# Expert stage with the up-product's weights held still and its result transposed; rows of the middle stage one step earlier

## The chip, the core and the metric

The kernel runs on one core of a Trainium2 chip. The metric is the device time of one launch in microseconds (us); of the kernel before, three runs gave a median of 3642.24 us (3637.07 to 3653.32).

## The reference

A small image tower on 128 images. Cut to what matters here, the last part routes each of N = 128 x 169 = 21632 tokens to 6 of 64 experts:

```python
topk_p, topk_i = jax.lax.top_k(softmax(x @ router_w.T + bias), 6)
topk_p = topk_p / (topk_p.sum(-1, keepdims=True) + 1e-9)
# tokens are packed by expert, at most C = N*6*2/64 of them for one expert; for the tokens xe of expert e:
h = silu(xe @ w_gate[e].T) * (xe @ w_up[e].T)     # 128 -> 64
y = h @ w_down[e].T                               # 64 -> 128
# each token gets the sum of its 6 results, weighted by topk_p, beside a shared expert's
```

Before it stand a tokenizer with an attention over 256 fixed neurons (the first stage), a product with fp8-rounded operands, a self-attention of each image's 169 tokens, and the router (the middle stage).

## The kernel before

Everything is float32 apart from a few bf16 operands. Each engine runs its own instruction stream; they meet by semaphores (named in the dictionary `n`). The program has four stretches.

**First stage** (function `front`, to about 640 us): the tokens of all images. The change does not touch it.

**Middle stage** (about 640 to 2126 us): two kinds of steps are braided by hand in `braid`. An image step ('b') takes 2 images: load `h1`, quantise (`norm_q`, `quant`), product (`ffn`, `ffn_out`), self-attention (`turn_x`, `scores`, `expo`, `mix`, `attn_out`), and stores the result to `h3d` in device memory. A row step ('r') takes 512 tokens back from `h3d` (`load_h3`, `stats_r`, `norm`), routes them (`turn_r`, `route`, `choose`, `count`, `place`) and computes the shared expert. Three image steps hold about as many tokens as two row steps; `place_of(r, late)` says at which position of the braid row step r begins. `LATE` = 6 is that position for row step 0 on PE, ACT and DVE; SyncE, which issues the loads, uses LATE - 1 = 5. There are 64 image steps and 43 row steps. Every row step ends on GpSimd (POOL) in `scatter`: 24 indirect DMAs, each sending 128 token rows to the places of one of their six experts in `xed`. A tiny memset (`pace`) stands between one indirect DMA and the next. The rows wait for them in 4 buffers (`xr`).

Ahead of the braid DVE computes some constants of the row steps (L1685 to L1697), with one small product of PE in between (`first_rows`).

**Tables** (about 2035 to 2080 us): which expert each block of 128 packed tokens belongs to (`texp`) and where it begins (`tin`).

**Expert stage** (to 3555 us on POOL): 270 groups (NQ) of TG = 4 blocks of 128 tokens, in a pipeline over the groups in which each engine goes through its parts in a written order; (lag, part) means that in step s the part works on group s - lag. SyncE loads the blocks (`load_rows`). PE runs (0, `turn_e`), (1, `up`), (3, `down`), (2, `turn_hh`). ACT runs (0, `copy_xe`), (1, `tanh_e`), (3, `copy_y`). DVE runs (1, `act_e`), (2, `copy_hT`), (0, `pick`). In `up` the four blocks' tokens are the stationary operand and the expert's 128 x 128 gate-and-up weights the moving one; the result has tokens in its rows, so `turn_hh` and `copy_hT` transpose the 64 hidden values before `down`. `copy_y` scales the results by the gate while it copies them to `yo` (ES = 4 buffers), and POOL's `spread` sends each block by an indirect DMA to its tokens' places in `ytk`, again with the `pace` memset in between. Both `up` and `down` read the expert's number into registers of PE (`entries`, L917). From step SUMS on, DVE also adds up the six results of tokens (`add_up`) beside it; after the last `spread` the remaining sums are taken (to the end at 3635 us).

Of the kernel before, what the change touches and what calls it, by code (L numbers as in the profile page):

```python
# [60 lines left out]
def after(eng, sem, value):  # L61

    if not isinstance(value, int) or value > 0:
        eng.wait_ge(sem, value)
# [59 lines left out]
def place_of(r, late):  # L124

    return late + 3 * (r // 2) + 2 * (r % 2)
# [771 lines left out]
def back(nc, io, sb0, sem, bank, wide, c, h1d, h3d, h4d, xed, ytk, out):  # L898
# [10 lines left out]
    def sb(name, shape, dt=F32):  # L909
        return sb0(name, shape, dt)  # L910
# [93 lines left out]
    xeT = sb("xeT", [128, 2, TG, 128])  # L1004
    the = sb("the", [128, 2, TG, F])
    ae = sb("ae", [128, TG, F])
    hh = sb("hh", [128, 2, TG, F])
    hT = sb("hT", [F, 2, TG, 128])
    yo = sb("yo", [128, ES, TG, D])
# [8 lines left out]
    for name in ("s_wt", "s_ws", "s_zr", "s_c", "s_c2", "s_h1",  # L1018
                 "mrs_r", "xq_r", "q_r", "xqb_r", "qt_done", "xqT_r", "ffn_done", "h2_r", "bnc",
                 "mvc_r", "sdb_r", "rb_r", "xn_r", "xt_done2", "xnT_r", "s_done", "e_r", "pv_done", "rzb_r", "h3_r",  # L1020
                 "bnd", "mvd_r", "sdc_r", "rc_r", "x4_r", "x4t_done", "x4T_r", "lo_done", "gate_done", "up_done", "lo_r", "top_r",
                 "rep_r", "mask_r", "nl_r", "cum_done", "slot_r", "valid_r", "dest0_r", "dest_r", "taken_r",
                 "dk_r", "zk_r", "idx_r", "which_r", "goal_r", "token_r", "ex_r", "d6_r", "e6_r", "s6_r", "den_r", "rden_r", "row_r",
                 "th_r", "sa_r", "hs_r", "sh_done", "h4_r",
                 "first_v", "first_p", "early_v", "early_p", "late_v", "late_p", "tab_ready", "tail_z", "paced",
                 "xet_done", "xeT_r", "geu_done", "the_r", "ae_r", "hh_r", "ht_done", "hT_r", "dn_done", "match_r", "found_r", "gi_r", "idxy_r", "yo_r",
                 "add1_r", "add2_r", "add3_r", "ot_r"):
        n[name] = sem(name)
# [25 lines left out]
    eH = (wide[0][:, 0:512], wide[0][:, 512:1024])  # L1054
    eO = (wide[1][:, 0:512], wide[1][:, 512:1024])
    SP, PE = mybir.EngineType.SP, mybir.EngineType.PE

    with nc.Block() as block:
# [45 lines left out]
        def _(sp):  # L1104
# [26 lines left out]
            def store_h4(g, slot, rnd):  # L1131
# [62 lines left out]
        def _(pe):  # L1194
# [99 lines left out]
            def up(q, slot, rnd):  # L1294

                experts = entries(PE, texp, TG * q, TG, NE - 1)
                pe.wait_ge(n["xeT_r"], q + 1)
                after(pe, n["hh_r"], q - 1)
                pe.nop(nofuse=True)
                for j, e in enumerate(experts):  # L1300
                    last = pe.matmul(eG[slot % 2][:, j * 128:(j + 1) * 128], xeT[:, slot % 2, j, :],  # L1301
                                     wgu[:, bass.ds(e, 1), :].rearrange("p o f -> p (o f)"), start=True, stop=True)
                last.then_inc(n["geu_done"], 1)

            def turn_hh(q, slot, rnd):
                pe.wait_ge(n["hh_r"], q + 1)
                after(pe, n["hT_r"], q - 1)
                pe.nop(nofuse=True)
                for j in range(TG):
                    last = pe.transpose(eH[slot % 2][0:F, j * 128:(j + 1) * 128], hh[:, slot % 2, j, :], ident[:, :])  # L1310
                last.then_inc(n["ht_done"], 1)

            def down(q, slot, rnd):
                experts = entries(PE, texp, TG * q, TG, NE - 1)
                pe.wait_ge(n["hT_r"], q + 1)
                after(pe, n["yo_r"], q - 1)
                pe.nop(nofuse=True)
                for j, e in enumerate(experts):
                    last = pe.matmul(eO[slot % 2][:, j * D:(j + 1) * D], hT[:, slot % 2, j, :],  # L1319
                                     wdt[:, bass.ds(e, 1), :].rearrange("p o f -> p (o f)"), start=True, stop=True)  # L1320
                last.then_inc(n["dn_done"], 1)
# [21 lines left out]
            def lists_late():  # L1343
# [9 lines left out]
                for part in range(3):  # L1353
# [3 lines left out]
                        .then_inc(n["late_p"], 1)  # L1357

            first_rows()
            braid(pe, *WHOLE, [('r', 1, halves(shared_up)), ('b', 0, turn_q), ('b', 0, ffn), ('b', 1, turn_x),  # L1360
                               ('b', 1, scores), ('r', 1, halves(count)), ('r', 1, halves(shared_down)), ('b', 1, mix),
                               ('r', 0, turn_r), ('r', 0, halves(route))], 0, GR)
            lists_early()
            lists_late()
            pe.wait_ge(n["tab_ready"], 2)
            pe.wait_ge(n["s_wt"], 32)
            pipeline(pe, 0, NQ, [(0, turn_e), (1, up), (3, down), (2, turn_hh)], ES)

        @block.scalar
        def _(a):  # L1370
# [85 lines left out]
            def copy_xe(q, slot, rnd):  # L1456
# [3 lines left out]
                    .then_inc(n["xeT_r"], 1)  # L1460

            def tanh_e(q, slot, rnd):
                a.wait_ge(n["geu_done"], q + 1)
                after(a, n["ae_r"], q - 1)
                a.activation(the[:, slot % 2, :, :], eG[slot % 2][:, :].rearrange("p (j f) -> p j f", j=TG)[:, :, 0:F],  # L1465
                             ACT.Tanh, scale=0.5).then_inc(n["the_r"], 1)

            def copy_y(q, slot, rnd):
# [4 lines left out]
                for j in range(TG):  # L1473
# [3 lines left out]

            braid(a, *WHOLE, [('r', 1, halves(tanh)), ('b', 0, norm_q), ('b', 1, root_x), ('r', 0, root_r), ('b', 0, copy_q),
                              ('b', 1, copy_x), ('r', 1, probs), ('b', 1, expo), ('r', 0, halves(copy_x4))], 0, GR)
            pipeline(a, 0, NQ, [(0, copy_xe), (1, tanh_e), (3, copy_y)], EI)  # L1480

        @block.vector
        def _(v):

            v.wait_ge(n["s_c"], 2)

# [197 lines left out]
            C = NE  # L1684
            link(v.tensor_copy(col[:, 12:13], eiota[:, 0:1]))  # L1685
            link(v.tensor_scalar(col[0:C, 5:6], col[0:C, 12:13], float(CR), None, ALU.mult))
            link(v.memset(col[C:C + 1, 12:13], 0.0))
            link(v.memset(col[C:C + 1, 2:3], 128.0 * 16384))
            link(v.memset(col[C:C + 1, 18:19], 128.0 * 16384))
            link(v.memset(col[C:C + 1, 8:9], float(ZR)))  # L1690
            link(v.memset(col[C:C + 1, 4:5], float(ZR)))
            link(v.tensor_copy(token[:, :], tokeni[:, :]))
            link(v.tensor_copy(jk[:, :, :].rearrange("p j k -> p (j k)"), jki[:, :]))
            link(v.tensor_scalar(col[0:C, 10:11], col[0:C, 5:6], 1.0, None, ALU.add))
            v.tensor_scalar(diag[:, :], ident[0:C, 0:C], col[0:C, 10:11], None, ALU.mult).then_inc(n["first_v"], 1)
            v.wait_ge(n["first_p"], 1)
            link(v.tensor_copy(first1[:, :], rB[:, 0:NE]))  # L1697

# [102 lines left out]

            def act_e(q, slot, rnd):
                half = slot % 2
                gu = eG[half][:, :].rearrange("p (j f) -> p j f", j=TG)
                v.wait_ge(n["the_r"], q + 1)
                after(v, n["hh_r"], q)
                v.scalar_tensor_tensor(ae[:, :, :], the[:, half, :, :], 1.0, gu[:, :, 0:F], ALU.add, ALU.mult)\  # L1807
                    .then_inc(n["ae_r"], 1)
                v.wait_ge(n["ae_r"], q + 1)
                after(v, n["ht_done"], q - 1)  # L1810
                v.tensor_tensor(hh[:, half, :, :], ae[:, :, :], gu[:, :, F:2 * F], ALU.mult).then_inc(n["hh_r"], 1)

            def copy_hT(q, slot, rnd):
                v.wait_ge(n["ht_done"], q + 1)
                after(v, n["dn_done"], q - 1)
                v.tensor_copy(hT[:, slot % 2, :, :].rearrange("p j d -> p (j d)"), eH[slot % 2][0:F, :])\  # L1816
                    .then_inc(n["hT_r"], 1)
# [26 lines left out]

            hidden = [(1, act_e), (2, copy_hT), (0, pick)]
            pipeline(v, 0, NQ, hidden, EI, end=SUMS - 1)
            weave(v, SUMS - 1, NQ + 2, NQ, hidden, EI, SUMS - 1, [(0, add_up)], NS)
            pipeline(v, 0, GR, [(0, add_up)], begin=NS)
# [58 lines left out]
```

## Time and profile before

| | |
|---|---|
| median of 3 runs | 3642.24 us |
| profiled execution: its own time | 3637.37 us |
| span from its first to its last instruction | 3635.5 us |
| busy: PE, weight loads, DVE, ACT, POOL | 71%, 52%, 62%, 44%, 76% of the span |
| mean granted TensorE clock | 0.739 |

The page of the profile gives each engine's busy share; the expert stage and the middle stage have different limits, so the shares of a stage are read from a table by windows, and the order of work inside a step from the timeline. PE is TensorE's matmuls, ACT is ScalarE, DVE is VectorE. A clock of 1.0 is 2.4 GHz, 0.5 is 1.2 GHz, and a mean between them tells the share of time at each.

### The profile page before, as it was taken

Reading aid. Unit: us, or ns where it says so; the run is one execution under the profiler, and the core shown is the slowest. Engines: PE = TensorE matmul, PEld = TensorE weight load, DVE = VectorE, ACT = ScalarE, POOL = GpSimd, SP = SyncE. Lnnn points to the kernel's source line nnn. Section 1 sums busy time; section 2 is a strip of 40 time slices with the busy share of each in tenths; the row PEclk is TensorE's granted clock in tenths of the full one; section 3 lists DMA queues with packets and bytes.
Section 4 is the critical chain, followed back from the end, with each engine's and each line's share of the span. In section 5 each row is a group of like instructions: output and inputs, shape, how many; then the busy total and the mean of one; then the engine's idle time right before and its main releaser. Section 6 shows DMA issues by size and latency. Waiting matters only on the chain. (4 is left out here: it accounts for less than half of the span.)

```text
span 3635.5 us, 70351 instructions
## 1 busy us (share of the span) xinstructions
PE 2571.4 (71%) x13821; PEld 1900.4 (52%) x13822; DVE 2243.2 (62%) x7707; ACT 1602.0 (44%) x4281; POOL 2756.3 (76%) x4607
## 2 busy tenths in 40 slices
PE   5998886577777777777775356766667778878760
PEld 4777775244344444444443245555556667667650
DVE  6999998466767766767766434444444444467645
ACT  5888886344444444444443033333333333333330
POOL 5777773038888888888888888888888888888880
PEclk8999998555656555656565579999998877777775
DMA  8777773313332323222222254334444333589838
GB/s 307 242 238 248 240 241 108 98 49 94 91 94 90 95 84 97 79 88 75 81 73 72 60 154 111 108 107 110 110 109 110 109 103 104 183 270 280 234 88 289
DMA packets 452407, 501.73 MB, mean 138 GB/s; under 512 B 68935, under 2 KB 406017, under 8 KB 440786
## 3 DMA queue, kind: packets, MB, share of 16 engines
q1 hardware_dynamic: 368066, 366.96, 34.1%
q0 software_dynamic: 83232, 126.60, 10.5%
q10 hardware_dynamic: 944, 6.63, 0.6%
q14 instruction: 142, 1.16, 0.1%
q8 instruction: 23, 0.38, 0.0%
HBM read 257.02 MB, written 264.08 MB: 143 GB/s over the span
## 5 line engine op out<-in xcount | busy, mean ns | idle before, releaser
L1080 POOL DMA_INDIRECT xed<-xr,idxs x1014 | 1001.2, 987 | 342.2 <-POOL pace L1085 178.1
L1092 POOL DMA_INDIRECT ytk<-yo,idxy x1080 | 1079.7, 1000 | 226.4 <-POOL pace L1098 205.0
L1474 ACT ACTIVATE yo<-wide,gi 128x128 f32<-128x128 f32 x1080 | 307.8, 368 | 916.4 <-DMA ytk<-yo,idxy 873.0
L1807 DVE SCALAR_TENSOR_TENSOR ae<-the,bank 128x256 f32<-128x256 f32 x270 | 113.6, 421 | 683.4 <-ACT the L1465 682.7
L1301 PE MATMUL bank<-wgu,xeT 128*128 x2160 | 367.0, 324 | 203.5 <-ACT xeT L1459 187.6
L1319 PE MATMUL wide<-wdt,hT 64*128 x2160 | 377.0, 325 | 148.4 <-DVE hT L1816 145.2
L1301 PEld LDWEIGHTS bank<-wgu,xeT 128*128 128x128 f32 x2160 | 324.9, 231 | 250.2 <-issue 249.6
L1319 PEld LDWEIGHTS wide<-wdt,hT 64*128 64x128 f32 x2160 | 318.8, 224 | 199.7 <-issue 196.2
L585 POOL TENSOR_TENSOR weff<-w,gam 128x384 f32<-128x384 f32 x338 | 305.2, 936 | 8.8 <-DMA tokb<-in_tokb 8.8
L1235 PE MATMUL wide<-xn,e 128*128 128x128 f32 (+3 forms) x1024 | 254.7, 370 | 35.0 <-ACT e L1391 35.0
L1291 PE MATMUL bank<-ident,xin 128*128 128x128 f32 x1080 | 198.5, 316 | 46.2 <-DMA xin<-xed 46.2
L1224 PE MATMUL bank<-xnT 128*128 128x169 f32 (+1 forms) x512 | 201.3, 521 | 41.9 <-ACT xnT L1381 41.9
L596 POOL TENSOR_TENSOR big<-big,scb 128x1024 f32<-128x1024 f32 (+1 forms) x43 | 103.9, 2417 | 162.9 <-ACT big L728 162.9
L1235 PEld LDWEIGHTS wide<-xn,e 128*128 128x128 f32 (+3 forms) x1024 | 146.3, 189 | 142.6 <-issue 75.6
L1310 PE MATMUL wide<-ident,hh 128*64 128x128 f32 x1080 | 202.2, 319 | 0.0
L617 PE MATMUL bank<-weff,xs 128*128 128x128 f32 x1690 | 198.5, 278 | 0.3 <-POOL weff L585 0.3
L617 PEld LDWEIGHTS bank<-weff,xs 128*128 128x128 f32 x1690 | 194.4, 194 | 1.9 <-issue 1.9
L1459 ACT ACTIVATE xeT<-bank 128x512 f32<-128x512 f32 x270 | 165.5, 613 | 64.3 <-PE bank L1291 64.2
L1816 DVE COPY hT<-wide 64x512 f32<-64x512 f32 x270 | 182.1, 674 | 13.2 <-PE wide L1310 12.8
L1291 PEld LDWEIGHTS bank<-ident,xin 128*128 128x128 f32 x1080 | 157.3, 167 | 50.9 <-issue 46.4
L1435 ACT ACTIVATE x4T<-wide 128x512 f32<-128x512 f32 (+1 forms) x43 | 25.4, 590 | 316.7 <-PE wide L1243 316.7
L1224 PEld LDWEIGHTS bank<-xnT 128*128 128x128 f32 (+1 forms) x512 | 89.6, 231 | 126.5 <-issue 110.0
(322 smaller groups left out, 5387.0 us busy)
## 6 DMA issues: line engine op xcount, KB each, us to landing
xin<-xed SPq DMA_DIRECT2D x1080, 74.0 KB
ytk<-zeros SPq DMA_DIRECT2D x42, 1536.0 KB, 9.6
yg<-ytk SPq DMA_DIRECT2D x42, 1536.0 KB
xs<-in_xcol SPq DMA_DIRECT2D x42, 1280.0 KB, 6.7
ytk<-yo,idxy POOLq DMA_INDIRECT x1080
xed<-xr,idxs POOLq DMA_INDIRECT x1014
H<-in_ximg SPq DMA_DIRECT2D x4, 2704.0 KB, 19.0
h1d<-H SPq DMA_DIRECT2D x42, 256.0 KB, 8.9
```

The source lines that it names most:

```text
L585: ins = p.tensor_tensor(weff[:, slot, j, k0:k1, :], w5[:, k0:k1, :], gam[:, bass.ds(TG * g + j, 1), k0:k1].rearrange("p o c -> p (o c)").u ...
L617: pe.matmul(psY[slot][:, j * D:(j + 1) * D], xs[:, slot, j, k, :], weff[:, slot, j, k, :], start=(j == 0 and k == 0), stop=False)
L1080: p.indirect_dma_start(xed[:, :], bass.IndirectOffsetOnAxis(ap=idxs[:, slot, j, k:k + 1], axis=0), xr[:, slot, j, :], None, bounds_check=Z ...
L1092: p.indirect_dma_start(ytk[:, :], bass.IndirectOffsetOnAxis(ap=idxy[:, slot, j:j + 1], axis=0), yo[:, slot % ES, j, :], None, bounds_check ...
L1224: last = pe.matmul(dst, xnT[:, i, 128 * h:128 * h + m], xnT[:, i, 0:T], start=True, stop=True)
L1235: last = pe.matmul(pP[0:m, 256 * i + D * h:256 * i + D * h + D], e[0:m2, i, 128 * h:128 * h + m], xn[0:m2, slot, 2 * i + h2_, :], start=(h ...
L1291: last = pe.transpose(eT_[slot % 2][:, j * 128:(j + 1) * 128], xin[:, slot, j, 0:D], ident[:, :])
L1301: last = pe.matmul(eG[slot % 2][:, j * 128:(j + 1) * 128], xeT[:, slot % 2, j, :], wgu[:, bass.ds(e, 1), :].rearrange("p o f -> p (o f)"), ...
L1310: last = pe.transpose(eH[slot % 2][0:F, j * 128:(j + 1) * 128], hh[:, slot % 2, j, :], ident[:, :])
L1319: last = pe.matmul(eO[slot % 2][:, j * D:(j + 1) * D], hT[:, slot % 2, j, :], wdt[:, bass.ds(e, 1), :].rearrange("p o f -> p (o f)"), star ...
L1474: last = a.activation(yo[:, slot % ES, j, :], eO[slot % 2][:, j * D:(j + 1) * D], ACT.Copy, scale=gi[:, slot, j, 0:1])
L1816: v.tensor_copy(hT[:, slot % 2, :, :].rearrange("p j d -> p (j d)"), eH[slot % 2][0:F, :])\
```

## The change

In the expert stage `up` makes the expert's weights the stationary operand and the tokens the moving one, so its result comes out transposed: 64 gate values and 64 up values in the partitions, tokens along the row. `turn_hh` and `copy_hT` fall away. The stationary operand is no longer read from `wgu` by PE: ACT copies the four blocks' weights to a buffer `wst` in a new part `copy_w`, the last of ACT's step, for which it reads the four experts' numbers into its own registers. `tanh_e` and `act_e` work on 64 partitions x 512 values instead of 128 x 256. `down`, `copy_y` and DVE's end of the pipeline come one step sooner (lag 2).

In the middle stage LATE goes from 6 to 5 for PE, ACT and DVE; SyncE keeps its places. The constants of the row steps move from ahead of the braid to behind its third position (FILLED = 3), with `first_rows` behind PE's third position.

```diff
-    LATE = 6
-    WHOLE = (0, place_of(GA, LATE) + 1, LATE)
+    LATE = 5
+    FILLED = 3
+    WHOLE = (FILLED, place_of(GA, LATE) + 1, LATE)
...
-            braid(sp, 0, place_of(GR + 2, LATE - 1) + 1, LATE - 1,
+            braid(sp, 0, place_of(GR + 2, LATE) + 1, LATE,
...
             def up(q, slot, rnd):
-                experts = entries(PE, texp, TG * q, TG, NE - 1)
+                pe.wait_ge(n["w_r"], q + 1)
                 pe.wait_ge(n["xeT_r"], q + 1)
                 after(pe, n["hh_r"], q - 1)
-                pe.nop(nofuse=True)
-                for j, e in enumerate(experts):
-                    last = pe.matmul(eG[slot % 2][:, j * 128:(j + 1) * 128], xeT[:, slot % 2, j, :],
-                                     wgu[:, bass.ds(e, 1), :].rearrange("p o f -> p (o f)"), start=True, stop=True)
+                for j in range(TG):
+                    last = pe.matmul(eG[slot % 2][:, j * 128:(j + 1) * 128], wst[:, slot % 2, j, :], xeT[:, slot % 2, j, :],
+                                     start=True, stop=True)
                 last.then_inc(n["geu_done"], 1)
-
-            def turn_hh(q, slot, rnd):
...
             def down(q, slot, rnd):
...
-                pe.wait_ge(n["hT_r"], q + 1)
+                pe.wait_ge(n["hh_r"], q + 1)
...
+            braid(pe, 0, FILLED, LATE, parts, 0, GR)
             first_rows()
...
+            braid(pe, *WHOLE, parts, 0, GR)
...
-            pipeline(pe, 0, NQ, [(0, turn_e), (1, up), (3, down), (2, turn_hh)], ES)
+            pipeline(pe, 0, NQ, [(0, turn_e), (1, up), (2, down)], ES)
...
+            def copy_w(q, slot, rnd):
+
+                experts = entries(AC, texp, TG * q, TG, NE - 1)
+                after(a, n["geu_done"], q - 1)
+                a.nop(nofuse=True)
+                for j, e in enumerate(experts):
+                    last = a.activation(wst[:, slot % 2, j, :], wgu[:, bass.ds(e, 1), :].rearrange("p o f -> p (o f)"),
+                                        ACT.Copy)
+                last.then_inc(n["w_r"], 1)
...
-            pipeline(a, 0, NQ, [(0, copy_xe), (1, tanh_e), (3, copy_y)], EI)
+            a.wait_ge(n["tab_ready"], 2)
+            a.wait_ge(n["s_wt"], 32)
+            pipeline(a, 0, NQ, [(0, copy_xe), (1, tanh_e), (2, copy_y), (0, copy_w)], EI)
...
-            braid(v, 0, CUT, LATE, order, 0, GR)
+            braid(v, 0, FILLED, LATE, order, 0, GR)
+            constants()
+            braid(v, FILLED, CUT, LATE, order, 0, GR)
...
-            hidden = [(1, act_e), (2, copy_hT), (0, pick)]
+            hidden = [(1, act_e), (0, pick)]
```

## Rows read from the trace of the kernel before

**Rows 1.** Windows: stretch, length, busy us of each engine (instructions), granted clock, DMA share, GB/s.

```profile
784.00:2126.00 1342.00, 926.49 (x3759) 531.15 (x3759) 892.42 (x3872) 530.86 (x1594) 1133.32 (x2027) 0.59 0.29 86
2126.00:3555.00 1429.00, 1035.06 (x6328) 890.41 (x6328) 673.21 (x1958) 504.48 (x1589) 1202.57 (x2161) 0.83 0.50 142
...
2950.00:3555.00 605.00, 460.81 (x2518) 401.43 (x2517) 333.13 (x852) 203.50 (x641) 512.45 (x889) 0.72 0.63 182
```

**Rows 2.** POOL's waits, middle then expert stage: total us, times, longest.

```profile
POOL xed L1080 <- issue: 155.9, 10, 134.3
...
POOL ytk L1092 <- POOL pace L1098: 205.0, 1069, 0.8
POOL ytk L1092 <- issue: 21.3, 10, 2.1
```

**Rows 3.** The two indirect DMAs: ns minimum/median/maximum, first and last start in us.

```profile
L1080 POOL DMA_INDIRECT xed<-xr,idxs x1014: 966/972/1492, 784.7 to 2125.3; - x169
...
L1092 POOL DMA_INDIRECT ytk<-yo,idxy x1080: 969/972/2371, 2126.6 to 3554.1; - x180
```

**Rows 4.** Timeline, one step of the expert stage: start, us, engine, line, [idle before].

```profile
2504.91 1.14 ACT L1474 ACTIVATE yo<-wide,gi 128x128 f32<-128x128 f32 x4 [3.12 <-DMA ytk<-yo,idxy]
...
2505.92 0.61 ACT L1459 ACTIVATE xeT<-bank 128x512 f32<-128x512 f32 x1
...
2506.78 1.15 PE L1301 MATMUL bank<-wgu,xeT 128*128 x8 [1.01 <-ACT xeT L1459]
...
2508.73 1.15 PE L1319 MATMUL wide<-wdt,hT 64*128 x8 [0.80 <-DVE hT L1816]
...
2509.81 0.63 PE L1310 MATMUL wide<-ident,hh 128*64 128x128 f32 x4
```

**Rows 5.** Loads of four table entries into registers (L917): ns minimum/median/maximum.

```profile
L917 PEldq TENSOR_LOAD <-texp x540: 327/333/917, 2084.7 to 3524.2; - x180
...
L917 SPq TENSOR_LOAD <-tin x270: 294/299/713, 2077.8 to 3494.6; - x135
```

**Rows 6.** ACT: a group by form (busy us, mean ns), then two timeline rows.

```profile
L717 ACT ACTIVATE big<-big 128x256 f32<-128x256 f32 x1 | 0.4, 416 | 0.0
...
651.65 1.65 ACT L1403 ACTIVATE xq<-h1s,mrs 128x128 f32<-128x128 f32 x4
...
666.33 0.51 ACT L1381 ACTIVATE xnT<-bank 128x169 f32<-128x169 f32 x2 [1.84 <-PE bank L1214]
```

**Rows 7.** Timeline, expert stage as its blocks arrive again.

```profile
2144.39 0.60 ACT L1459 ACTIVATE xeT<-bank 128x512 f32<-128x512 f32 x1 [9.96 <-PE bank L1291]
...
2149.32 1.16 PE L1319 MATMUL wide<-wdt,hT 64*128 x8
...
2150.51 1.14 ACT L1474 ACTIVATE yo<-wide,gi 128x128 f32<-128x128 f32 x4 [0.70 <-PE wide L1319]
```

**Rows 8.** Timeline, expert stage while the clock is at its low level.

```profile
2999.97 1.92 PE L1301 MATMUL bank<-wgu,xeT 128*128 x8
...
3001.82 2.07 PE L1319 MATMUL wide<-wdt,hT 64*128 x8
```

**Rows 9.** Timeline, the first positions of the middle stage's braid.

```profile
653.41 0.43 DVE L1507 TENSOR_SCALAR xq<-xq 128x512 f32<-128x512 f32 x1 [0.18 <-ACT xq L1403]
...
683.98 0.75 DVE L1523 SCALAR_TENSOR_TENSOR h<-bank,fscale,h1s 128x512 f32<-128x512 f32 x1
...
685.74 0.38 DVE L1494 BATCH_NORM_AGGREGATE mvc<-bstc 128x2 f32<-128x6 f32 x4
...
689.64 5.27 PE L1235 MATMUL wide<-xn,e 128*128 128x128 f32 x16 [1.35 <-ACT e L1391]
...
691.47 0.43 DVE L1507 TENSOR_SCALAR xq<-xq 128x512 f32<-128x512 f32 x1 [5.35 <-ACT xq L1403]
...
704.90 0.43 DVE L1507 TENSOR_SCALAR xq<-xq 128x512 f32<-128x512 f32 x1 [5.87 <-ACT xq L1403]
...
714.38 0.39 SPq L1127 DMA_DIRECT2D h3s<-h3d  x1
```

More of the change, by code:

```diff
@@ L1004, in back @@
     xeT = sb("xeT", [128, 2, TG, 128])
[L1005 to L1008, printed above, removed]
+    the = sb("the", [F, 2, TG * 128])
+    wst = sb("wst", [128, 2, TG, 2 * F])
+    ae = sb("ae", [F, TG * 128])
+    hT = sb("hT", [F, 2, TG * 128])
     yo = sb("yo", [128, ES, TG, D])
@@ L1464, in tanh_e @@
                 after(a, n["ae_r"], q - 1)
-                a.activation(the[:, slot % 2, :, :], eG[slot % 2][:, :].rearrange("p (j f) -> p j f", j=TG)[:, :, 0:F],
-                             ACT.Tanh, scale=0.5).then_inc(n["the_r"], 1)
+                a.activation(the[:, slot % 2, :], eG[slot % 2][0:F, :], ACT.Tanh, scale=0.5).then_inc(n["the_r"], 1)
             def copy_y(q, slot, rnd):
@@ L1684, in _, with constants @@
             C = NE
[L1685 to L1697, printed above, removed]
+            def constants():
+                v.wait_ge(n["s_c"], 2)
+                link(v.tensor_copy(col[:, 12:13], eiota[:, 0:1]))
+                link(v.tensor_scalar(col[0:C, 5:6], col[0:C, 12:13], float(CR), None, ALU.mult))
+                link(v.memset(col[C:C + 1, 12:13], 0.0))
+                link(v.memset(col[C:C + 1, 2:3], 128.0 * 16384))
+                link(v.memset(col[C:C + 1, 18:19], 128.0 * 16384))
+                link(v.memset(col[C:C + 1, 8:9], float(ZR)))
+                link(v.memset(col[C:C + 1, 4:5], float(ZR)))
+                link(v.tensor_copy(token[:, :], tokeni[:, :]))
+                link(v.tensor_copy(jk[:, :, :].rearrange("p j k -> p (j k)"), jki[:, :]))
+                link(v.tensor_scalar(col[0:C, 10:11], col[0:C, 5:6], 1.0, None, ALU.add))
+                v.tensor_scalar(diag[:, :], ident[0:C, 0:C], col[0:C, 10:11], None, ALU.mult).then_inc(n["first_v"], 1)
+                v.wait_ge(n["first_p"], 1)
+                link(v.tensor_copy(first1[:, :], rB[:, 0:NE]))
             def rows_of(width, start, end, base, pad):
@@ L1803, in act_e @@
                 half = slot % 2
-                gu = eG[half][:, :].rearrange("p (j f) -> p j f", j=TG)
                 v.wait_ge(n["the_r"], q + 1)
                 after(v, n["hh_r"], q)
-                v.scalar_tensor_tensor(ae[:, :, :], the[:, half, :, :], 1.0, gu[:, :, 0:F], ALU.add, ALU.mult)\
+                v.scalar_tensor_tensor(ae[:, :], the[:, half, :], 1.0, eG[half][0:F, :], ALU.add, ALU.mult)\
                     .then_inc(n["ae_r"], 1)
                 v.wait_ge(n["ae_r"], q + 1)
[L1810 to L1814, printed above, removed]
                 after(v, n["dn_done"], q - 1)
-                v.tensor_copy(hT[:, slot % 2, :, :].rearrange("p j d -> p (j d)"), eH[slot % 2][0:F, :])\
-                    .then_inc(n["hT_r"], 1)
+                v.tensor_tensor(hT[:, half, :], ae[:, :], eG[half][F:2 * F, :], ALU.mult).then_inc(n["hh_r"], 1)
             order = [('b', 1, ffn_out), ('r', 1, halves(silu_gate)), ('b', 0, quant), ('r', 0, stats_r), ('b', 1, root_x),
```

26 lines of the change are left out of this document (9 added, 17 removed).

## Prediction, made before the changed kernel was run

> **What bounds the kernel now.** I read first the windows by stage, since the page's shares mix stages. In the middle stage POOL is busy 84% of the time and in the expert stage again 84% [rows 1]; PE comes to 69% and 72%. Then POOL's waits: it stands idle for 134 us once, before the first rows are routed, and after that for no engine at all [rows 2]. Its remaining pauses are its own, 0.19 us behind each `pace` memset and ten of about 2 us. The first and the last start of the two indirect DMAs say the same: 1014 of them in 784.7 to 2125.3 us, 1080 in 2126.6 to 3554.1 us, 1.32 us each, without a break between the two stages [rows 3]. So from 785 us to 3555 us the end is set by POOL's 2094 indirect DMAs, and four of them, one group of the expert stage, take 4 x 1.32 = 5.29 us. In a step of that stage ACT's `copy_y` waits for POOL's DMAs to free a buffer [rows 4]: whatever PE and DVE save there is hidden, as long as their own round stays below 5.29 us. The question is what the round is after the change.
>
> **Expert stage, what goes.** `turn_hh` (four transposes, 0.63 us at the high clock) and `copy_hT` leave PE and DVE. Neither is on POOL's path, so this is worth nothing by itself. `up` keeps its eight passes. `tanh_e` and `act_e` handle 64 x 512 instead of 128 x 256; DVE loses one long copy and its two remaining operations grow by some 0.3 us each, well inside its idle time (it is busy 673 of 1429 us [rows 1]): no price.
>
> **Expert stage, what comes.** `copy_w` is the last part of ACT's step s and `up` of the same group is on PE in step s+1, ahead of `down` of the group before. That closes a ring that was open. `up`(s-1) waits for `copy_w`(s-1); `down`(s-2) stands behind `up`(s-1) in PE's order; `copy_y`(s-2) waits for `down`(s-2); `copy_w`(s) stands behind `copy_y`(s-2) in ACT's order. One turn of this ring is one step, and no buffer loosens it, since each link is an order within an engine or a true dependence. Before, nothing that PE waited for came behind `copy_y` of the same step. I price the ring link by link, for the clock's high level:
> - ACT's last copy to PE's first pass: 2505.92 + 0.61 = 2506.53, `up` starts at 2506.78: 0.25 us [rows 4].
> - `up`'s eight passes to the start of the next product: 2508.73 to 2509.81 = 1.08 us for `down`'s eight, taken for `up` as well [rows 4].
> - start of `down` to start of `copy_y` where ACT was waiting for it: 2149.32 to 2150.51 = 1.19 us [rows 7].
> - `copy_y`'s four copies until the next ACT instruction: 2504.91 to 2505.92 = 1.01 us [rows 4].
> - the load of four table entries on ACT: no such load is in the trace; on SyncE it takes 0.30 us, on PE 0.33 us [rows 5]. I take 0.33, as ACT works in order; below, it could be hidden (0).
> - four 128 x 128 copies from SBUF to SBUF. A 128 x 256 one takes 0.416 us, two 128 x 169 ones with a plain Copy 0.51 us together, so 0.20 us from one to the next; four with two pointers each take 1.65 us [rows 6]. Lower bound 0.51 + 2 x 0.20 = 0.91, upper bound 1.65; the copies have no pointers, so I take 1.0.
>
> Sum: 0.25 + 1.08 + 1.19 + 1.01 + 0.33 + 1.0 = **4.86 us**, just below POOL's 5.29. With both lower bounds 4.44, with the upper one 5.51. Work that lies beside the ring: `copy_xe`, `tanh_e` (both under `up` and `down`), `turn_e` (under `copy_y` and `copy_w`), DVE's part.
>
> At the clock's low level `up` takes 1.85 us until `down` can start, and `down` 2.07 + 0.03 = 2.10 [rows 8]. The same sum is 0.25 + 1.85 + 2.10 + 1.01 + 0.33 + 1.0 = **6.54 us**, well above 5.29. The kernel before can live with such phases: PE works there through them without a stop [rows 8] and catches up from ACT's four buffers. The ring has 0.4 us to catch up with per fast step and loses 1.25 in each slow one.
>
> By the Trainium skill (Runtime: NRT & Kernel Launch, section "Instruction fetch mechanics") a register load costs about 200 ns for each register. That would be 0.8 us for four and, as an estimate from that page, a ring 0.5 us longer. The rows speak against it: 0.30 to 0.33 us for all four [rows 5].
>
> **How much of the time the clock is low** decides, then. Before, its mean is 0.83 in the expert stage, 0.72 in its last 600 us, and 0.59 in the middle stage, where PE waits often and long [rows 1]. A mean of 0.83 is 34% of the time at the low level; 0.70 is 60%. After the change PE has less to do in a step (1.08 + 1.08 + about 0.6 of 4.86 us, 57% at the high level, where it had 1.08 + 1.08 + 0.63 + 0.6 = 3.4 of 5.29, 64%) and all of its idle time in one piece of 2.1 us, while ACT copies; before, it was cut into two of about 1 us (the bracketed 1.01 and 0.80 [rows 4]). Both point toward the middle stage's behaviour, so I take 0.70, between 0.83 and 0.59 and nearest the 0.72 row. Mean step: 60% of the time at 6.54 and 40% at 4.86 give 0.60/6.54 + 0.40/4.86 = 0.174 steps per us, that is 5.75 us.
>
> **From the step to the end.** The first eight steps are run early; the pipeline then stands until blocks arrive again at 2144.4 us [rows 7], 264 steps before its end, when POOL has about four of its groups behind it. Those 264 steps at 5.75 us are 1518 us. With the middle stage's gain (below, 6.8 us) they end at 2144.4 - 6.8 + 1518 = 3656, and POOL's last group at about 3661, against 3554.1 + 1.0 = 3555 before: **+106 us**. The sums behind it (80 us) don't change.
>
> **Middle stage.** Row steps begin one fill step earlier: 691.47 to 704.90 = 13.4 us [rows 9], and POOL's first indirect DMA with them. Against it:
> - The constants leave the head, but the first quantisation waits for ACT's `xq` anyway, by 0.18 us [rows 9]: nothing won.
> - They now stand behind position 2, which ends at 683.9. DVE needs some 3 us for them and then `first_rows`, which PE reaches only after the `mix` that starts at 689.64 and takes 5.27 us: 694.9. With product and copy (about 1 us) DVE goes on at 695.9 instead of 683.98. Its next work, L1523 and the statistics to 685.74 + 0.38 = 686.12, is 2.1 us long, so the next quantisation starts at 698.1 instead of 691.47 [rows 9]: 6.6 us lost. Net **-6.8 us**; bounds -13.4 (all hidden) and 0 (a second such stall).
> - The load of `h3` now has no free step. For row step 0 it is issued at 714.38 [rows 9], 721.0 after the shift, while DVE asks for it behind the quantisation of position 5, which starts at 704.90 + 13.4 + 6.6 = 724.9: 4 us and that quantisation's own five operations are its cover. Later row steps have `choose` and `place` in between. `store_h4`, `store_h3` and `load_h1` keep their places in SyncE's queue. If cover fails it costs DVE a few us per two row steps, and DVE has a third of the middle stage idle [rows 1]: nothing.
>
> From then on POOL runs without a gap, as before, so these 6.8 us reach the end in any case.
>
> **Sum:** 3637.4 (the profiled run's own time) + 106 = 3743 us. That run lies 4.9 us under the median of the three, less than the cases are apart; I predict 3745 us.
>
> **Rivals.**
> - *POOL stays the bound* (not slower). The ring then costs nothing and only -6.8 us remain: 3630 us. It decides at a mean step of 5.3 us, that is at a granted clock of 0.83 (0.34/6.54 + 0.66/4.86 = 0.188, 5.33 us), just what the stage has now; or at a shorter `copy_w`. For it: the ring is under POOL's pace at the high level. Against it: PE's fewer passes and its single long pause. The clock rule of the Trainium skill (TensorE: Matmul & The Clock Gate, section "HAM oscillation — how this bites in real kernels") points to this rival: it lays the drop to waits longer than this ring has. The trace disagrees: the 0.72 row comes from steps whose pauses are about 1 us.
> - *The ring at its long end* (slower still): clock mostly low, as in the middle stage (0.59, 82% of the time: 6.15 us, +107 more, 3850 us), all low (6.54 us, 3952 us), or copies at 1.65 us at my clock (+0.65 us x 264 = +172, 3915 us).
> - *The change does better than a shift*: both stage edits gain and POOL's DMAs also run faster than 1.32 us when other engines touch memory less. Every 0.01 us on each of 2094 is 21 us: 3610 us. Nothing in the trace promises it.
>
> **Chances.** Forecast case (ring with a mixed clock, 3665 to 3830) 0.52; long end 0.18; POOL stays the bound 0.22; better than that 0.08. The case of slower holds most of the chance, and its own range is 3665 to 3915. The range that should hold 8 in 10 reaches down into the rival: 3628 to 3885. About 0.5% (18 us) is what a measurement of this kernel can tell from no change. Faster by over that 0.07, within 0.22, slower 0.71.
>
> **What would show it.** In the profile after: POOL waiting for ACT's `yo` in the expert stage (now never); PE's `up` waiting for ACT's `wst` copies; the first `ytk` DMA near 2120 us; `copy_y` waiting for PE instead of for POOL's DMAs; a clock near 0.70 in the stage; the register load on ACT near 0.33 us and four copies in about 1.0 us. If POOL still waits for nothing, the ring argument is wrong or too dear; if the clock stays above 0.83, the forecast's main term is.

## The result and the profile after

| | before | after |
|---|---|---|
| median | 3644.44 us | 3859.03 us |
| range of the runs | 3637.07 to 3653.32 us | 3853.71 to 3868.91 us |
| profiled execution's span | 3635.5 us | 3863.9 us |
| mean granted TensorE clock, whole span | 0.739 | 0.600 |

The ratio is 1.0588, with a 95% interval of 1.0573 to 1.0604: the change costs 5.9%, or 215 us. The forecast was 3745 us, 103 us over the same kernel. The direction was as forecast; the size was half of what happened.

First the windows of the kernel after (stretch, length, busy us of PE, PEld, DVE, ACT, POOL with instructions, granted clock, DMA share, GB/s). The first row answers to the middle stage of [rows 1], the other two to the expert stage.

```profile
778.00:2119.00 1341.00, 943.52 (x3786) 538.07 (x3786) 898.17 (x3905) 542.25 (x1644) 1125.74 (x2013) 0.59 0.28 85
2119.00:3780.00 1661.00, 1355.44 (x5300) 1131.80 (x5298) 656.41 (x1706) 797.07 (x2648) 1195.71 (x2173) 0.50 0.44 123
2200.00:3200.00 1000.00, 831.84 (x3247) 694.15 (x3248) 332.44 (x977) 490.01 (x1629) 705.37 (x1299) 0.50 0.34 91
```

The middle stage is as it was. In the expert stage POOL has fallen from 84% to 72% and the granted clock from 0.83 to 0.50: PE runs at 1.2 GHz through practically the whole stage, although it is busy 83% of the time from 2200 to 3200 us. Then the waits of that stage, with total us, times and the longest:

```profile
ACT the L1468 <- PE bank L1300: 441.5, 259, 2.2
ACT yo L1476 <- PE wide L1310: 379.9, 265, 1.5
...
PE bank L1300 <- ACT wst L1461: 286.4, 264, 14.2
POOL ytk L1092 <- issue: 283.9, 222, 2.2
POOL ytk L1092 <- POOL pace L1098: 178.9, 854, 1.0
ACT yo L1476 <- DMA ytk<-yo,idxy: 14.7, 1, 14.7
```

Against [rows 2] POOL has 222 pauses instead of 10, once in nearly every group. The profile puts them down to "issue", where I had expected it to name ACT's `yo`; that POOL waits there for the next group is read from the timeline below: its DMA at 2405.27 comes 0.83 us after `copy_y` has ended (2403.30 + 1.14), and the next group's, at 2411.37, again 0.83 us after. ACT waits for POOL's DMAs once; in the same stage of the kernel before it did so 255 times:

```profile
ACT yo L1474 <- DMA ytk<-yo,idxy: 873.0, 255, 29.4
```

Now `copy_y` waits for `down`, and `up` waits for the copies in 264 steps, the number of steps of the forecast. One turn of the ring in the timeline:

```profile
2403.30 1.14 ACT L1476 ACTIVATE yo<-wide,gi 128x128 f32<-128x128 f32 x4 [1.44 <-PE wide L1310]
2404.31 0.92 ACT L1461 ACTIVATE wst<-wgu 128x128 f32 x4
...
2405.27 0.97 POOL L1092 DMA_INDIRECT ytk<-yo,idxy  x1 [1.37 <-issue]
2405.28 2.08 PE L1300 MATMUL bank<-xeT,wst 128*128 128x128 f32 x8 [1.08 <-ACT wst L1461]
...
2407.29 2.08 PE L1310 MATMUL wide<-wdt,hT 64*128 x8
...
2409.29 1.11 PE L1291 MATMUL bank<-ident,xin 128*128 128x128 f32 x4
2409.40 1.14 ACT L1476 ACTIVATE yo<-wide,gi 128x128 f32<-128x128 f32 x4 [1.41 <-PE wide L1310]
...
2411.39 2.07 PE L1300 MATMUL bank<-xeT,wst 128*128 128x128 f32 x8 [0.98 <-ACT wst L1461]
```

From `up` to `up` it is 2405.28 to 2411.39, **6.11 us**: `up` 2.01 until `down` starts, `down` 2.11 until `copy_y`, 1.01 until the copies, and 0.98 until the next `up`. POOL needs 5.29 and then stands. The steps alternate between about 6.1 and 6.2 us (the one before this, from 2399.08, took 6.20); from 2405.28 to the last `up` at 3765.36 there are 221, **6.15 us in the mean**.

**Where the 228.4 us between the two spans are.** From the first `xed` to the first `ytk` of POOL: 785.5 to 2129.2 = 1343.7 us, against 1341.9 in [rows 3], +1.8. From the first to the last `ytk`: 1651.2 us against 1427.5, **+223.7**. Middle stage until the first scatter: -7.5. First stage: +8.3, which is not the change's doing (last section). Behind the last `ytk`: +2.1.

### The profile page after: what moved, and what is told of

Read it like the earlier page. It is cut to its first block and busy times, and to the rows that moved or that the text cites. A ratio compares the mean times of both kernels' runs of the same rounds, so it can differ in the third digit from the quotient of the medians.

```text
span 3863.9 us, 68859 instructions
## 1 busy us (share of the span) xinstructions
PE 2895.0 (75%) x12741; PEld 2140.7 (55%) x12742; DVE 2224.5 (58%) x7437; ACT 1897.3 (49%) x5360; POOL 2742.8 (71%) x4607
## 5 line engine op out<-in xcount | busy, mean ns | idle before, releaser
L1300 PE MATMUL bank<-xeT,wst 128*128 128x128 f32 x2160 | 559.6, 441 | 290.0 <-ACT wst L1461 290.0
L1812 DVE SCALAR_TENSOR_TENSOR ae<-the,bank 64x512 f32<-64x512 f32 x270 | 183.3, 679 | 951.5 <-ACT the L1468 950.4
L1300 PEld LDWEIGHTS bank<-xeT,wst 128*128 128x128 f32 x2160 | 480.7, 328 | 396.9 <-ACT wst L1461 304.1
L1310 PE MATMUL wide<-wdt,hT 64*128 x2160 | 559.1, 438 | 0.3 <-DVE hT L1816 0.3
L1310 PEld LDWEIGHTS wide<-wdt,hT 64*128 64x128 f32 x2160 | 479.8, 325 | 60.8 <-issue 60.8
L1468 ACT ACTIVATE the<-bank 64x512 f32<-64x512 f32 x270 | 159.3, 590 | 459.4 <-PE bank L1300 449.4
L1291 PE MATMUL bank<-ident,xin 128*128 128x128 f32 x1080 | 300.8, 433 | 19.6 <-DMA xin<-xed 19.6
L1461 ACT ACTIVATE wst<-wgu 128x128 f32 x1080 | 248.2, 323 | 0.1
L1291 PEld LDWEIGHTS bank<-ident,xin 128*128 128x128 f32 x1080 | 193.1, 217 | 81.2 <-issue 79.5
L1816 DVE TENSOR_TENSOR hT<-ae,bank 64x512 f32<-64x512 f32 x270 | 186.3, 690 | 11.9
```

What stands on the lines that cost most here:

```text
L1291: last = pe.transpose(eT_[slot % 2][:, j * 128:(j + 1) * 128], xin[:, slot, j, 0:D], ident[:, :])
L1300: last = pe.matmul(eG[slot % 2][:, j * 128:(j + 1) * 128], wst[:, slot % 2, j, :], xeT[:, slot % 2, j, :], start=True, stop=True)
L1461: last = a.activation(wst[:, slot % 2, j, :], wgu[:, bass.ds(e, 1), :].rearrange("p o f -> p (o f)"), ACT.Copy)
L1816: v.tensor_tensor(hT[:, half, :], ae[:, :], eG[half][F:2 * F, :], ALU.mult).then_inc(n["hh_r"], 1)
```

## The experiments

Each kernel was timed beside the kernel before on the same chip; ratios are to that. Its median was 3643 to 3651 us in these groups of runs, so where two kernels lie close the ratios are compared and not the times.

**1. The order alone** (`w_first`). It tells apart whether the order or the added work costs the time.

```diff
-            pipeline(a, 0, NQ, [(0, copy_xe), (1, tanh_e), (2, copy_y), (0, copy_w)], EI)
+            pipeline(a, 0, NQ, [(0, copy_w), (0, copy_xe), (1, tanh_e), (2, copy_y)], EI)
```

> The changed kernel with one edit: on ACT the weight copies stand first in the step instead of last. Every instruction stays the same, only the order changes. Theory (the ring): what costs 6.1 us in a step is the order, in which up waits for the copies, which wait for the result copies, which wait for down, which waits for up. With the copies first, that dependence takes two steps instead of one, POOL's 5.29 us bind again, and the time is near 3630 us (3637.4 of before less 7 of the middle stage), even if the clock stays at its low level, since PE's work at that level is 1.1 + 2.1 + 2.1 = 5.3 us in a step; up to 3650 if it stays low all the time. Rival 1 (ACT's added work, or its traffic on SBUF, slows the stage whatever the order): 3860 us as now. Rival 2 (up with stored weights makes PE slower by itself): 3860 us too, with PE busy without a pause.

Measured: 3630.1 us, ratio 0.9955 (0.9940 to 0.9971). Its windows, then its waits in the expert stage:

```profile
2200.00:3200.00 1000.00, 823.22 (x3842) 693.86 (x3841) 408.68 (x1169) 555.48 (x1928) 840.53 (x1541) 0.66 0.42 117
```

```profile
ACT yo L1476 <- DMA ytk<-yo,idxy: 637.9, 233, 27.4
...
PE bank L1300 <- ACT wst L1461: 127.5, 89, 3.5
```

The whole loss is gone with every instruction still there: POOL is back at 84% and `copy_y` waits for its DMAs again. The clock is 0.66 all the same, well below what I had named as the break-even, and it costs nothing: without the ring, PE's step at the low level is only its own work. The waits of `up` for the copies are down to 89.

**2. More work for PE** (`fill4`, `fill2`). Transposes of the identity into a part of PSUM that nobody reads are added behind `down`, four or two in each step.

```diff
-            pipeline(pe, 0, NQ, [(0, turn_e), (1, up), (2, down)], ES)
+            def fill(q, slot, rnd):
+                for j in range(4):
+                    pe.transpose(wide[0][:, j * 128:(j + 1) * 128], ident[:, :], ident[:, :])
+
+            pipeline(pe, 0, NQ, [(0, turn_e), (1, up), (2, down), (2, fill)], ES)
```

> The changed kernel with work added: four transposes of the identity into a PSUM region nobody reads, at the end of PE's step, where PE now waits about 1 us for the weight copies. Theory (the ring at the low clock level): the ring at the high level is 0.05 + 1.08 + 1.19 + 1.01 + 0 + 0.92 = 4.3 us, under POOL's 5.29. If a fuller PE brings the clock up, the time falls to about 3630 us although PE does more. If the clock stays at 0.50, PE's own work becomes 1.1 + 2.1 + 2.1 + 1.1 = 6.4 us in a step, and the time rises by 0.3 us x 264 = 80 us to about 3940 us. Rival (the clock has no part in it, the copies alone set the step): 3860 us, with a clock that may be either.

> The changed kernel with two added transposes at the end of PE's step instead of four. At the low level PE's work is then 1.1 + 2.1 + 2.1 + 0.55 = 5.8 us of a ring of 6.1, so a pause of some 0.3 us is left in each step; with four it was 6.4 us and none. Theory (at the low level the ring leaves PE a pause in every step, and as long as it does, the clock does not rise): clock 0.50, 3860 us. Rival (the clock follows PE's amount of work): a clock between 0.50 and 0.76 and a time between 3640 and 3800 us.

Measured: four transposes 3638.05 us, ratio 0.9979 (0.9967 to 0.9992); two 3863.76 us, ratio 1.0592 (1.0570 to 1.0615). The windows of `fill4`:

```profile
2200.00:3200.00 1000.00, 816.38 (x4633) 703.68 (x4632) 413.96 (x1171) 584.36 (x1930) 839.40 (x1539) 0.78 0.42 115
```

and of `fill2`:

```profile
2200.00:3200.00 1000.00, 901.01 (x3575) 763.31 (x3575) 332.97 (x976) 489.08 (x1623) 708.40 (x1299) 0.50 0.34 91
```

1080 useless transposes make the kernel 221 us faster, while the clock comes up to 0.78. With half of them PE is busier still over this stretch (90% against 82%) and the clock stays at 0.50. The two shares can't be compared as they stand, since the 82% mix both levels; experiment 5 has the low level alone. The forecast for two transposes (a pause is left in each step, the clock stays) held, with a pause of about 0.6 us where 0.3 was expected.

The ring is still closed in `fill4`, and so shows its length at the high level:

```profile
2198.02 1.16 PE L1300 MATMUL bank<-xeT,wst 128*128 128x128 f32 x8 [1.10 <-ACT wst L1465]
...
2202.28 1.16 PE L1300 MATMUL bank<-xeT,wst 128*128 128x128 f32 x8 [1.00 <-ACT wst L1465]
```

That is 4.26 us, and 4.35 in the mean of 41 such steps between 2400 and 3400 us: the 4.3 of the expectation, where the prediction had 4.86. My arithmetic for PE's low-level step was too high by some 0.4 us (starts follow each other more closely than the rows' durations add up to): with four transposes it is about 6.0 us, not 6.4, so at that level the ring leaves a small pause there too, 0.21 us in a row of the next experiment (2793.21), right behind which the clock rose all the same.

**3. The fill for half of the steps** (`fill_split`). It asks whether a high clock would keep itself up.

```diff
-            pipeline(pe, 0, NQ, [(0, turn_e), (1, up), (2, down)], ES)
+            pipeline(pe, 0, NQ, [(0, turn_e), (1, up), (2, down), (2, fill)], ES, end=136)
+            pipeline(pe, 0, NQ, [(0, turn_e), (1, up), (2, down)], ES, begin=136)
```

> The changed kernel with the four added transposes at the end of PE's step in steps 0 to 135 only, none from step 136 on. It asks whether the ring holds the clock down or whether the low clock is only what the stage happened to begin with. Theory A (each step of the ring leaves PE pausing, and that is what keeps the clock at its low level): the first half runs at POOL's pace with a clock near 0.76, the second falls to 0.50 and 6.11 us a step, and the time is about 3638 + 134 x 0.82 = 3748 us. Theory B (either level keeps itself up, and a high start is enough): the second half stays at POOL's pace and the time is near 3635 us.

Measured: 3723.51 us, ratio 1.0234 (1.0214 to 1.0254). Windows around the step where the fill ends (2797 us):

```profile
2770.00:2800.00 30.00, 21.55 (x139) 18.50 (x138) 12.22 (x36) 17.70 (x60) 25.43 (x49) 0.89 0.40 106
2800.00:2830.00 30.00, 21.60 (x102) 17.99 (x101) 10.22 (x30) 15.32 (x51) 23.86 (x45) 0.65 0.38 105
2830.00:2860.00 30.00, 24.83 (x99) 20.75 (x98) 10.56 (x30) 14.54 (x50) 25.61 (x47) 0.50 0.37 103
...
2890.00:2920.00 30.00, 24.75 (x98) 20.51 (x98) 10.23 (x30) 14.90 (x50) 20.91 (x39) 0.50 0.34 92
```

PE's timeline there:

```profile
2793.21 2.08 PE L1300 MATMUL bank<-xeT,wst 128*128 128x128 f32 x8 [0.21 <-ACT wst L1466]
2795.22 1.17 PE L1310 MATMUL wide<-wdt,hT 64*128 x8
...
2803.11 1.16 PE L1300 MATMUL bank<-xeT,wst 128*128 128x128 f32 x8 [1.79 <-ACT wst L1466]
...
2808.31 1.53 PE L1300 MATMUL bank<-xeT,wst 128*128 128x128 f32 x8 [2.37 <-ACT wst L1466]
...
2827.38 2.07 PE L1300 MATMUL bank<-xeT,wst 128*128 128x128 f32 x8 [0.98 <-ACT wst L1466]
```

The clock is at its high level when the fill ends, falls within three steps behind pauses of 1.8 and 2.4 us, and does not come back: in each step the ring leaves PE a pause of about 1 us. The kernel after began its stage at the low level and stayed there, this one came down to it from the high one. POOL still works without a pause until about 2890 us, from groups that ACT had made ahead of it: 13 steps in which nothing is lost, 13 x 0.82 = 11 of the 25 us by which the run beat my 3748. The rest I can't assign; runs of `fill4`, from whose 3638 I had reckoned, lie between 3630 and 3647.

**4. More and fewer copies** (`dbl_last`, `dbl_first`, `half_last`). They measure the ring's slope.

```diff
-    wst = sb("wst", [128, 2, TG, 2 * F])
+    wst = sb("wst", [128, 2, 2 * TG, 2 * F])
...
-                for j, e in enumerate(experts):
+                for j, e in [(TG + j, e) for j, e in enumerate(experts)] + list(enumerate(experts)):
```

> The changed kernel with the weight copies made twice (once into a spare part of wst that nobody reads), still last in ACT's step: pure added work of 0.92 us a step on ACT, which then is busy 4.2 us of a step. Theory (the ring): every us of the copies is on the path, 0.92 x 264 = 243 us more, 4102 us. Rival (ACT's amount of work or SBUF traffic is what costs, or the clock alone): ACT has the time free, so clearly less than that, 3860 to 3950 us.

> The same doubled copies, but first in ACT's step. Theory: no ring of one step, the added 0.92 us lies beside POOL's 5.29 us, so the time is that of the single copies in this order, 3630 us, at most 3645. Rival (amount of work): slower than 3630 by as much as the doubling costs in the other order.

In `dbl_first` ACT's order is that of `w_first` as well. In `half_last` the loop stops after two copies and `up` reads `wst[:, slot % 2, j % 2, :]`, so the results of two blocks in four are other numbers.

> The changed kernel with only two of the four weight copies in each group (the third and fourth block use the weights of the first two, so their results are other numbers), still last in ACT's step. Theory: the ring is 0.46 us shorter. If the clock stays at 0.50, a step is 6.11 - 0.46 = 5.65 us and the time 3859 - 121 = 3738 us, with PE pausing half a us. If the shorter pause lets the clock rise, the ring goes under 5.29 us and the time is 3630 us. Rival (order is without meaning, the stage pays per copy by some contention): the same 3738 us, but with a pause of PE as long as now.

Measured: `dbl_last` 4071.88 us, ratio 1.1180 (1.1161 to 1.1199); `dbl_first` 3640.74 us, ratio 0.9988 (0.9978 to 0.9998); `half_last` 3758.13 us, ratio 1.0313 (1.0296 to 1.0330). The same added copies cost 213 us on the ring and some 10 beside it. PE's timeline of `dbl_last`:

```profile
2401.21 2.07 PE L1300 MATMUL bank<-xeT,wst 128*128 128x128 f32 x8 [1.85 <-ACT wst L1461]
...
2408.11 2.08 PE L1300 MATMUL bank<-xeT,wst 128*128 128x128 f32 x8 [1.77 <-ACT wst L1461]
```

and of `half_last`:

```profile
2399.61 2.08 PE L1300 MATMUL bank<-xeT,wst 128*128 128x128 f32 x8 [0.67 <-ACT wst L1461]
...
2405.40 2.07 PE L1300 MATMUL bank<-xeT,wst 128*128 128x128 f32 x8 [0.66 <-ACT wst L1461]
```

The steps shown are 6.90, 6.11 and 5.79 us for eight, four and two copies, all at a clock of 0.50. They alternate in each kernel, so the mean is the better measure: from these rows to the last `up` (3972.32, 3765.36 and 3660.70 us) it is 6.95, 6.15 and 5.76 us over 226, 221 and 219 steps. A copy costs 0.20 us whichever way it is changed, and not the 0.23 that I had put (the busy time of a group of four divided by four, though the first copy is longer). 264 x 0.80 = 211 of the 213 us that the doubling cost; the two copies taken away give 0.39 us a step, 264 x 0.39 = 103 us, and the kernel gained 101 where I had expected 121. In that kernel PE's pause shrank as the ring theory has it, from 0.98 to 0.66 us in the steps shown, and not to the old length as its rival had it.

**5. Just ahead of `copy_y`** (`w_third`).

```diff
-            pipeline(a, 0, NQ, [(0, copy_xe), (1, tanh_e), (2, copy_y), (0, copy_w)], EI)
+            pipeline(a, 0, NQ, [(0, copy_xe), (1, tanh_e), (0, copy_w), (2, copy_y)], EI)
```

> The changed kernel with the weight copies just ahead of copy_y in ACT's step instead of just behind it: one part moved past one other. ACT then copies while down runs. Theory: the ring is cut by that alone, 3630 us. Rival (the copies must be far ahead of up, not only ahead of copy_y): between 3640 and 3860 us, with up still waiting for wst in each step.

Measured: 3645.34 us, ratio 0.9987 (0.9974 to 1.0001). The ring is cut by moving the copies past that one part: of the 5.9% nothing is left. It is still some 0.3% above `w_first` (0.9955), which the 3630 us of the theory did not have. Its windows, then PE's timeline:

```profile
2200.00:3200.00 1000.00, 940.96 (x3838) 792.82 (x3837) 408.43 (x1165) 553.74 (x1918) 840.17 (x1538) 0.54 0.42 116
...
2600.00:2800.00 200.00, 197.34 (x777) 165.55 (x775) 79.96 (x234) 111.41 (x387) 168.57 (x311) 0.50 0.40 109
```

```profile
2403.71 2.07 PE L1300 MATMUL bank<-xeT,wst 128*128 128x128 f32 x8
...
2408.80 2.08 PE L1300 MATMUL bank<-xeT,wst 128*128 128x128 f32 x8
```

Here PE works without a pause, at the low level, 5.09 us from `up` to `up`: just inside POOL's 5.29. From 2600 to 2800 us it is busy 99% and the clock stays at 0.50 throughout. So neither a pause in each step nor a low busy share is needed for a low clock.

**6. The two stages apart** (`expert_only`, `middle_only`).

> The changed expert stage with the middle stage of before. Both stages are taken to be independent, as POOL runs without a gap across them: 3859 + 7 = 3866 us. If the earlier rows of the middle stage had cost something in the expert stage (more blocks waiting at its start, another phase of the clock), it would come out under 3859 us.

> The kernel before with only the middle stage's edits (rows a step sooner, constants behind the third position). Theory: 13.4 us sooner less a stall of 6.6 us of DVE behind first_rows, so 7 us faster than before, ratio 0.998, and POOL's wait before the first scatter is 127 us instead of 134. Rival (the load of h3, which lost its free step, makes later row steps wait): no difference or slower, with POOL waiting for DVE or ACT later in the stage.

Measured: the new expert stage alone 3866.23 us, ratio 1.0599 (1.0582 to 1.0615); the new middle stage alone 3640.03 us, ratio 0.9980 (0.9968 to 0.9991). Both are where the sum had them: the 7 us of the middle stage and the loss of the expert stage add up. POOL's waits up to the first scatter in `middle_only`:

```profile
POOL xed L1081 <- issue: 145.5, 9, 125.3
```

134.3 us [rows 2] have become 125.3, and the other eight pauses are not longer than before: the load of `h3` holds nothing up.

**7. The best of both** (`w_first_head`, `head_only`). The constants and `first_rows` go back ahead of the braid, LATE stays 5; once with the expert stage of `w_first`, once with that of before.

```diff
-            braid(v, 0, FILLED, LATE, order, 0, GR)
-            constants()
-            braid(v, FILLED, CUT, LATE, order, 0, GR)
+            braid(v, 0, CUT, LATE, order, 0, GR)
```

> The order that took the ring away (weight copies first in ACT's step), with the middle stage's rows still a step sooner, but the constants and first_rows back ahead of the braid, where the kernel before has them. Theory: the stall of 6.6 us that I put on first_rows behind PE's mix goes, since ahead of the braid DVE only waits for ACT there; so POOL's first scatter comes 13.4 us sooner than before instead of 7, and the time is 3630 - 6.6 = 3624 us, ratio 0.995. Rival (the constants push the first quantisation back, or the rows then wait for something else): no better than 3630 us.

> The kernel before with its own expert stage; rows of the middle stage a step sooner, constants and first_rows left ahead of the braid. Theory: 13.4 us sooner all through, 3643 - 13 = 3630 us, ratio 0.9963. If it equals the one with the changed expert stage and copies first, the held weights bring nothing of their own under POOL's bound.

Measured: `w_first_head` 3632.33 us, ratio 0.9953 (0.9938 to 0.9969); `head_only` 3635.19 us, ratio 0.9961 (0.9947 to 0.9975). POOL's first wait in `w_first_head`:

```profile
POOL xed L1079 <- issue: 140.9, 9, 120.8
```

It is 13.5 us shorter than before and 5.5 shorter than in `w_first` (126.3), so the stall on `first_rows` was real and goes. In the time it can't be told: 0.9953 against 0.9955. The kernel with the old expert stage is as fast within the intervals, so held weights bring nothing that these runs can show, as POOL sets the pace either way. `w_first`, `w_first_head` and `head_only` beat the kernel before by 0.4 to 0.5% and the changed one by 6%; `w_first` differs from the change in one line.

## Why the prediction came out as it did

1. **The ring: right.** Its links and its 264 steps are there, and cutting it at either of two places (experiments 1 and 5) takes the loss away.
2. **Its size: too long at both levels.** At the low one I had 6.54 us; it is 6.11 in the step shown and 6.15 in the mean. At the high one I had 4.86, and `fill4` has 4.35. The register load of ACT takes 0.31 us, as I had priced it, but stands on no path:

```profile
L917 ACTq TENSOR_LOAD <-texp x270: 305/309/523, 2088.8 to 3763.4; - x135
```

   `copy_w` starts 1.01 us after `copy_y` did, the same distance as to the plain ACT instruction before [rows 4], so the load ran while the copies of `copy_y` were still going (term 0.33, measured 0). The hand-over from ACT to PE, 0.25, is 0.05 from the end of the last copy (2404.31 + 0.92 = 5.23, `up` at 5.28). `up` is 2.01 instead of 1.85; four copies are 0.92 instead of 1.0.
   This bears on the direction too. With 6.15 and 4.35 and the clock of 0.70 the forecast's formula gives 0.60/6.15 + 0.40/4.35 = 0.1895 steps per us, 5.28 us a step: POOL's own pace, and no loss. That the kernel came out slower, as forecast, rests on the clock going all the way down, which the forecast did not have. Two errors stood against each other here, and the direction is in part luck.
3. **The granted clock of 0.70: the step that failed.** The share of time at the low level was practically 100%, not 60%. By itself this would have added 264 x (6.54 - 5.75) = 209 us; the shorter ring takes 264 x 0.39 = 103 of them away. The 264 steps took 1617 us where the forecast had 1518, from this row to the end of PE's last `down` at 3771.8:

```profile
2154.67 0.60 ACT L1452 ACTIVATE xeT<-bank 128x512 f32<-128x512 f32 x1 [10.81 <-PE bank L1291]
```

   That is 99 of the 122 us missing from the profiled run. The fault is in the argument, not only in the number: I took the clock as a share that lies between two rows, and compared busy shares at the high level. But level and ring act on each other. At the low level the kernel before had more work for PE than POOL leaves time for, so it went through such a phase without a pause [rows 8], and its clock came up again; I had read those rows and not drawn the conclusion. From `up` at 2999.97 to the next it is 5.56 us, over POOL's 5.29, without a pause, and `down` at 3007.06 is back at 1.16 us:

```profile
3005.53 1.60 PE L1301 MATMUL bank<-wgu,xeT 128*128 x8
```

   The ring takes just that away, since there PE must pause in every step. In the kernel after and in experiment 3 the clock then stays low, from a low start and from a high one. That it is the pause which holds it there is argued and not shown: `w_third` is low without one.
   The Trainium skill (TensorE: Matmul & The Clock Gate, section "HAM oscillation — how this bites in real kernels") blames waits for DMA that are longer than the pauses here, which led to the rival that POOL stays the bound. The trace disagrees for this kernel: in experiment 3 the clock fell behind pauses of 1.8 and 2.4 us, and in the kernel after it is 0.50 with pauses of about 1 us. The same page, section "A second HAM failure mode: psum-queue depth-cycling", tells of a clock that swings because of short idle pieces between groups of matmuls; that is nearer to what was measured, though here it did not swing but stayed low.
4. **The break-even at a clock of 0.83: too high.** It came from the two lengths that were too long. With 6.15 and 4.35 the same formula puts it at about 0.70, and `fill4`, its ring closed, ran at 0.78 with nothing lost. It also holds for the ring alone: `w_first` runs at 0.66 and `w_third` at 0.54 with nothing lost. The bound there is PE's own low-level step of 5.09 us.
5. **Middle stage, -6.8: right.** -7.5 in the profile. `first_rows` waits behind `mix` and DVE waits for it, as in these rows of PE:

```profile
697.89 5.28 PE L1235 MATMUL wide<-xn,e 128*128 128x128 f32 x16 [1.35 <-ACT e L1384]
703.10 0.68 PE L1317 MATMUL wide<-diag,ones 64*128 64x64 f32 x2
```

6. **When the ring starts: missed.** I took 2144.4 less 6.8 us. Rows of SyncE in the kernel after, then in the kernel before:

```profile
2083.61 23.46 SPq L1145 DMA_DIRECT2D xin<-xed  x32
2107.58 41.06 SPq L1178 DMA_DIRECT2D xed<-zrow  x64
2149.46 10.34 SPq L1145 DMA_DIRECT2D xin<-xed  x16
```

```profile
2078.47 20.01 SPq L1145 DMA_DIRECT2D xin<-xed  x32
2099.25 39.45 SPq L1178 DMA_DIRECT2D xed<-zrow  x64
```

   The loads of the next blocks stand in SyncE's queue behind 64 writes of zero rows, and those behind the loads of the first eight groups, which wait for the ring's buffers. Blocks came again at 2149.46; before, the first of those loads was at 2139.53. Of these 9.9 us, 5.1 are there when the first load is issued (the tables were ready that much later), 3.2 are added up to the first zero row and 1.6 behind it. Only 0.8 are the earlier stages (+8.3 - 7.5) and 1.8 the longer stretch of scatters; some 7 us remain, which the forecast did not have. I had counted the first eight steps as free because nothing waited for POOL there, and had not followed SyncE's queue past them. That explains the part from the loads on; why the tables came later than the scatters do I have not followed.
7. **Where POOL ends: a little short.** I let its last DMA come 5 us behind PE's last step; it is 9.6 us (3769.75 + 2.07 = 3771.8 for `down`, 3781.4 for POOL), since POOL has two groups to go.

Together: 99 (clock and ring), 7 (late start), 5 (POOL's end), 8.3 (first stage), 1.8 (scatters), 2.1 (behind the last `ytk`) and -0.7 (middle stage) are the 122 us between the forecast's 3743 and the profiled run's 3866, within the rounding. Of the rivals, the long end of the ring was the one that came true: "all low" with its 6.54 us gave 3952 us, and with the measured 6.15 it gives 3952 - 264 x 0.39 = 3849.

## What to carry to other kernels

Before a part is put at the end of an engine's step, follow what it feeds: if the consumer stands in its own engine's order ahead of the work on which the same engine waits, a ring of one step closes. By the argument of the links more buffers would not open it (no run tried that); moving the part past one other part does. Price such a ring at each clock level by itself, and ask whether PE still pauses at the low one in every step. The four kernels here that kept a pause of about 0.6 us or more in each step (the kernel after, `dbl_last`, `half_last`, `fill2`) stayed at the low level for the whole stage, so that case gets a price of its own beside the mean of the rows of before. And work removed from PE is no gain by itself while another engine sets the pace; here the added transposes of experiment 2 bought back 221 us, but the right cure was the order.

## What the runs showed of the hardware that was not expected

- The granted clock stayed at 0.50 with PE busy 83% (the kernel after), 89% (`half_last`) and 90% (`fill2`) of the time from 2200 to 3200 us, and even with 99% in `w_third` from 2600 to 2800. It was 0.78 at 82% (`fill4`) and 0.87 at 73% (before), where both levels are mixed. Pauses at the low level were 1.8 us, 0.98, 0.66 and about 0.6 where it stayed at 0.50, and 0.2 or less where it rose; but `w_third` has practically none. What lets it rise is therefore not settled by these runs.
- A single DVE instruction of the first stage takes several us now and then. The group of that line in the kernel after, then in the kernel before (ns minimum, median, maximum):

```profile
L780 DVE TENSOR_SCALAR xh<-H,mv,rs x169: 333/650/8726, 57.6 to 607.1; 128x128 f32 x136, 128x128 f32<-128x128 f32 x33
```

```profile
L780 DVE TENSOR_SCALAR xh<-H,mv,rs x169: 332/650/1022, 57.7 to 598.5; 128x128 f32 x136, 128x128 f32<-128x128 f32 x33
```

  The 8.7 us stall comes in some profiles and not in others, whatever the edit: `expert_only`, `fill4`, `dbl_first`, `half_last` and `head_only` have it (8.4 to 9.1 us) and reach the end of the first stage at 646 to 647 us; `w_first`, `dbl_last`, `fill_split` and `middle_only` have at most 3.7 us there and reach it at 637 to 640. It is the +8.3 us in the sum of the first section. What it waits for, the records don't show.
